# A language-model tower on one core: other PSUM banks for the token keys, the last FFN chunk alone done block by block, the first token queries moved to the end of a sequence, and a reordered prologue

## The chip, the cores and the metric

The kernel runs on one core of one Trainium2 chip. The metric is the device time of one execution in microseconds. A core has TensorE (PE, which has a queue of its own for weight loads, PEld), VectorE (DVE), ScalarE (ACT), GpSimd (POOL) and SyncE (SP), which issues the DMAs here. PSUM, to which TensorE writes, has eight banks of 128 x 512 float32.

## The reference, cut to what matters

Four sequences (rows of `x`) of 512 token numbers under 256 go through three stages; each later stage takes the layer norm of what went before and adds its result to it.

```python
# token stage (T = 512, V = 256)
e = one_hot(idx, V)
K = (tril(v[rel]) @ e) @ Wk.T;  Q = e @ Wq.T
h = where(causal, Q @ K.T, 0) @ (e @ Wv.T) + 0.001
# attention stage: 16 heads of 16
q, k, v = split(layernorm(h) @ qkv_w.T + qkv_b)
h = h + softmax(q @ k.T / 4) @ v @ out_w.T + out_b
# FFN stage: 1024 hidden, with low-rank terms made from rows 1 to 16 of x itself
x = layernorm(h)
m1, m2 = outer products of the even and the odd ones of x's rows 1 to 16
h = h + gelu(x @ W1.T + scale * x @ m1.T + b1) @ W2.T + scale * (...) @ m2.T + b2
```

## The kernel before

**Two halves.** Most products are made from numbers split into a high half (`_h`, rounded to fp32r) and a low half (`_l`, the rest): ScalarE copies the high half out of PSUM, VectorE subtracts it to get the low half, and TensorE then needs three passes (high by high, high by low, low by high) into one bank.

**Sequences in a loop.** A prologue takes sequence 0 through the token stage, its projections, and the first head group's row maxima. Then `sequence(b, True)` runs three times in a hardware loop and `sequence(3, False)` once. Each engine has its own instruction stream, written out in order; the streams meet only at counting semaphores (`wait("name", k)` waits for the k-th count of this sequence, `wait_next` for that of the next one). Within a pass of the loop, the work of the next sequence is woven in: its token stage into the attention of this one, and its first 18 row maxima into the FFN.

**Row maxima.** The softmax needs the largest score of each row, 64 blocks of 128 rows per sequence. `scores_for_max` (L975) has TensorE write one block of scores (128 x 512) to a bank, and `max_of` (L648) has VectorE reduce it. Blocks 0 to 15 (`MG` = 16) belong to the first head group. In the loop these use bank 5 alone, so block n waits until VectorE has reduced block n-1; in the prologue they use three banks.

**The top of a pass (TensorE).** `qg_product` (L877) makes the token queries in four parts, `ev_product` (L896) the token values in four, `mix_product` (L886) the token keys in two, in banks 0 and 1. Between them come single blocks of scores. Then TensorE waits for `mix_l` (both low halves of the keys, L572), because the first transposed scores (`scoresT_block`, L1021) go to banks 0, 1 and 2. Sixteen steps of four transposed scores follow, ScalarE exponentiates each (L476), and `weigh_values` (L1034) multiplies by the values.

**The FFN (TensorE).** The 1024 hidden units go in eight chunks k of 128. `up` (L1200, six matmuls) and `up_low` (L1204) make a chunk, ScalarE applies Gelu (L519) and copies the high half (L513), and VectorE's `hidden_low` (L809) makes the low half. Then `down(k, i)` (L1209, three matmuls of 128 x 272) adds it into token block i, for i = 0 to 3. `hidT` holds two chunks, so the high half of chunk k waits until `down` of chunk k-2 is done. For k = 0 to 5 TensorE's order is: scores 2k, `down(k)`, scores 2k+1, then (k below 4) `up(k+4)` and `up_low`. Chunks 6 and 7 are done block by block, each block preceded by one block of scores. VectorE's order is: low half of k, maxima 2k and 2k+1.

**The end of a pass.** Per token block, VectorE copies the low-rank part out of the sum (L821) and adds the rest to `h` (L825). TensorE makes the next sequence's third and fourth query-key product (`qk_product`, L956), turns the maxima (L982) and the low-rank rows (L1262), makes scores 16 and 17, waits for `low2_l` (L835) and ends with four small products (L1273).

**The prologue.** GpSimd splits weights (L338), fills `v_ext`, the two stacks (L345, L346) and the small selectors (L348 to L350) with constants, takes two inverse deviations (L356) and makes the low halves of the FFN weights (L365). VectorE makes low halves of the other weights (`weight_low`, L559), one-hot rows (L539, L543), the norm (`apply_norm`, L609), and fills the selectors with tiny casts (L684 to L687). SyncE moves queries and keys into the stacks (L260, L265), and ScalarE's third query-key copy (L430) waits until both first stacks have landed (`first_used`).

Of the kernel before, what the change touches and what calls it, by code (L numbers as in the profile page):

```python
# [30 lines left out]
LEAD = MG + 8  # L31
EARLY = MG + 2
# [15 lines left out]
def tower_kernel(nc, A):  # L48
    ctx = ExitStack()
    with ctx:  # L50
# [72 lines left out]
        def f32(ap):  # L123
            return ap.bitcast(F32)
# [41 lines left out]
        QG, EV, MIX = (0, 1, 0, 1), (0, 1, 2, 3), (0, 1)  # L166
        ATT_FIRST, TOK_FIRST = (2, 3, 0, 1), (2, 3)
# [6 lines left out]
        def max_bank(n, first=False):  # L174

            if n < MG:
                return 4 + n % 3 if first else 5
            return 5 + n % 2 if n < LEAD else 3 + n % 3

        def scoresT_bank(n):  # L180
# [26 lines left out]
            hid_sum=8, gelu_made=8, hid_h=8, hid_l=8, hid_used=6, sum_done=4, out_made=2)  # L207
# [111 lines left out]
        def _(pool):  # L319
# [42 lines left out]

            for n, (stage, w, part) in enumerate(FFN_STAGE):
# [173 lines left out]
        def _(dve):  # L537
# [28 lines left out]
            for n in (0, 1):  # L566
                weight_low(n)

# [96 lines left out]
            weight_low(2)  # L665
# [15 lines left out]
            weight_low(3)  # L681
            dve.wait_ge(sel_zeroed, 4)
            for g in (0, 32):
                dve.tensor_copy(sel1[0][:, g:g + 4], ident[:, 1:9:2]).then_inc(sel_made, 1)  # L684
                dve.tensor_copy(sel2[0][:, SHIFTS + g:SHIFTS + g + 4], ident[:, 9:17:2]).then_inc(sel_made, 1)
            dve.tensor_copy(sel1[1][:, 64:68], ident[:, 1:9:2]).then_inc(sel_made, 1)
            dve.tensor_copy(sel2[1][:, SHIFTS + 64:SHIFTS + 68], ident[:, 9:17:2]).then_inc(sel_made, 1)  # L687
            dve.reduce_max(token_of[:, :], ident[0:LR, 0:LR].rearrange("p (g i) -> p i g", i=4), axis=AX.X)\
                .then_inc(sel_made, 1)
# [8 lines left out]
            def sequence(b, more):  # L698
# [56 lines left out]
                for i in range(2):  # L755
                    apply_norm(xn, h, i).then_inc(S["h_normed"], 1)
                wait("rows_h", 1)
# [566 lines left out]
```

## Time and profile before

| | |
|---|---|
| median of three runs | 558.62 us (557.69 to 559.38) |
| the profiled execution's own time | 558.71 us |
| its span in the trace | 557.0 us |
| TensorE busy | 480.9 us, 86% of the span |
| VectorE / ScalarE / GpSimd busy | 340.6 / 256.9 / 72.6 us |
| mean granted TensorE clock | 0.93 of full speed |

Times in the trace count from the span's start. The first pass of the loop begins with the token queries at 77.00 us, the second at 199.90, so a pass is 122.9 us. A TensorE matmul of 512 columns that follows another starts 0.23 us after it at full clock (2.4 GHz) and 0.43 us after it at a granted clock of 0.50 (1.2 GHz). Busy time overlaps between engines; what an engine costs is seen in the waits of the engine that sets the end.

### The profile page before, as it was taken

The page shows a single profiled execution, that of the slowest core. Times are in us where ns is not written, and L with a number is a line of the kernel's source. Part 1 is how long each engine was busy: PE and PEld are TensorE (multiplying, and loading weights), DVE is VectorE, ACT ScalarE, POOL GpSimd, SP SyncE. Part 2 cuts the span into 40 slices and gives each one's busy share as a digit, 9 for nine tenths or more (in the row PEclk, how much of TensorE's full clock was granted, in tenths as well). Part 3 has the DMA queues.
Part 4 walks back from the last instruction along what each step waited for, and adds up shares of the span by engine and source line. Part 5 has one row for each costly group of instructions (what it writes and reads, how often), then busy time and mean ns, then how long its engine had stood idle before and what let it go on. Part 6 is the DMA issues. An engine that isn't in the chain of part 4 may idle for free.

```text
span 557.0 us, 7979 instructions
## 1 busy us (share of the span) xinstructions
PE 480.9 (86%) x2584; PEld 334.3 (60%) x2584; DVE 340.6 (61%) x708; ACT 256.9 (46%) x473; POOL 72.6 (13%) x86
## 2 busy tenths in 40 slices
PE   4838388999999788999999879999998789995994
PEld 2726155556768674566777765465777655533793
DVE  2385467775565668774665678865665777713424
ACT  1601035666543256666533247666443236683331
POOL 4863000001010040001010220001010310000200
PEclk9977669999999889999999889999999858999899
DMA  7304430400061022300160042200160053000001
GB/s 227 141 1 65 49 52 7 59 2 2 20 102 14 1 67 33 55 1 0 43 89 0 0 88 39 27 1 0 47 85 0 1 95 57 4 2 1 1 0 39
DMA packets 14836, 21.12 MB, mean 38 GB/s; under 512 B 3168, under 2 KB 7136, under 8 KB 14816
## 3 DMA queue, kind: packets, MB, share of 16 engines
q1 hardware_dynamic: 14816, 20.87, 20.8%
q8 instruction: 11, 0.18, 0.1%
q14 instruction: 9, 0.07, 0.1%
HBM read 5.92 MB, written 2.10 MB: 14 GB/s over the span
## 4 chain that ended last, share of the span: by engine, by line
issue 45%; PE 37%; DVE 6%; POOL 5%; DMA 3%; ACT 3%; SPq 1%; DVEq 0%; POOLq 0%
PE bank L1209 9%; PE bank L1200 9%; PE bank L975 4%; PE bank L1021 3%; PE bank L1034 2%; POOL rstd L356 2%; POOL w_l L365 2%; PE bank L956 2%; DVE hot L809 1%; PE bank L1204 1%; POOL h L374 1%; PE bank L1184 1%; DMA q_stack<-qk_l 1%; PE bank L859 1%; PE bank L938 1%
## 5 line engine op out<-in xcount | busy, mean ns | idle before, releaser
L648 DVE TENSOR_REDUCE row_max<-bank 128x1 f32<-128x512 f32 x256 | 164.7, 684 | 75.0 <-PE bank L975 74.9
L476 ACT ACTIVATE probs<-bank 128x512 f32<-128x512 f32 x256 | 136.5, 601 | 81.2 <-PE bank L1021 80.6
L975 PE MATMUL bank<-k_stack,q_stack 80*128 80x512 f32 x256 | 112.2, 454 | 22.7 <-DVE row_max L648 11.0
L1021 PE MATMUL bank<-q_stack,k_stack 98*128 98x512 f32 x256 | 102.8, 436 | 5.2 <-DVE tokT_l L572 4.4
L1021 PEld LDWEIGHTS bank<-q_stack,k_stack 98*128 98x128 f32 x256 | 47.0, 194 | 65.1 <-ACT probs L476 34.8
L975 PEld LDWEIGHTS bank<-k_stack,q_stack 80*128 80x128 f32 x256 | 52.8, 208 | 43.2 <-DVE row_max L648 21.9
L1034 PE MATMUL bank<-probs,v_ext 128*32 128x512 f32 x512 | 69.0, 612 | 0.7 <-ACT probs L476 0.7
L1209 PE MATMUL bank<-w_h,hot 128*128 128x272 f32 x256 | 57.9, 302 | 2.0 <-DVE hot L809 2.0
L356 POOL TENSOR_TENSOR rstd<-var_eps,minus_half 128x2 f32<-128x2 f32 (+1 forms) x12 | 11.3, 942 | 300.5 <-DVE var_eps L599 300.5
L1209 PEld LDWEIGHTS bank<-w_h,hot 128*128 128x128 f32 x256 | 45.4, 200 | 4.0 <-DVE hot L809 1.7
L513 ACT ACTIVATE hot<-probs 128x512 fp32r<-128x512 f32 x32 | 20.2, 631 | 48.5 <-PE bank L1209 48.3
L1209 PE MATMUL bank<-w_l,hot 128*128 128x272 f32 x128 | 38.4, 300 | 0.0
L809 DVE TENSOR_TENSOR hot<-probs,hot 128x512 fp32r<-128x512 f32 x32 | 21.7, 685 | 15.5 <-ACT hot L513 15.5
L387 POOL TENSOR_TENSOR h<-h,b_row 128x256 f32<-128x256 f32 x16 | 11.4, 738 | 120.5 <-PE bank L1209 101.4
L1209 PEld LDWEIGHTS bank<-w_l,hot 128*128 128x128 f32 x128 | 25.9, 202 | 1.7
L1200 PE MATMUL bank<-xT_h,w_h 128*128 128x512 f32 x64 | 22.7, 430 | 2.3 <-ACT probs L519 1.3
L519 ACT ACTIVATE probs<-bank,b_col 128x512 f32<-128x512 f32 x32 | 21.5, 673 | 5.5 <-PE bank L1204 5.5
L626 DVE TENSOR_TENSOR xT_l<-bank,xT_h 128x512 fp32r<-128x512 f32 x16 | 10.6, 686 | 21.7 <-ACT xT_h L425 21.7
L430 ACT ACTIVATE qk_h<-bank,qk_bias 128x512 fp32r<-128x512 f32 x16 | 10.8, 683 | 28.0 <-PE bank L956 14.5
L1034 PEld LDWEIGHTS bank<-probs,v_ext 128*32 128x32 f32 x512 | 10.1, 108 | 19.1 <-ACT probs L476 9.5
L1200 PE MATMUL bank<-xT_h,w_l 128*128 128x512 f32 x64 | 20.5, 402 | 0.0
L632 DVE SCALAR_TENSOR_TENSOR qk_l<-bank,qk_bias,qk_h 128x512 fp32r<-128x512 f32 x16 | 11.9, 746 | 13.7 <-ACT qk_h L430 13.6
(173 smaller groups left out, 747.3 us busy)
## 6 DMA issues: line engine op xcount, KB each, us to landing
k_stack<-qk_h SPq DMA_DIRECT2D x32, 128.0 KB, 4.2
q_stack<-qk_h SPq DMA_DIRECT2D x32, 128.0 KB, 5.0
k_stack<-qk_l SPq DMA_DIRECT2D x16, 128.0 KB, 3.8
q_stack<-qk_l SPq DMA_DIRECT2D x16, 128.0 KB, 5.3
out_dram<-h SPq DMA_DIRECT2D x16, 128.0 KB, 1.7
probs<-in_idx_dram SPq DMA_DIRECT2D x5, 256.0 KB, 3.3
probs<-in_wqkvT_dram SPq DMA_DIRECT2D x1, 768.0 KB, 6.7
probs<-in_w2T_dram SPq DMA_DIRECT2D x1, 768.0 KB, 9.0
```

The source lines that it names most:

```text
L356: pool.tensor_tensor(rstd[:, first:last], var_eps[:, first:last], minus_half[:, first:last], ALU.pow)\
L476: act.activation(probs_ring[:, s % PROBS, i, :], bank[scoresT_bank(n)], ACT.Exp, scale=float(HD) ** -0.5).then_inc(S["exped"], 1)
L513: act.activation(hidT[0][:, k % RING, :], gelu[:, k % GELUS, :], ACT.Copy).then_inc(S["hid_h"], 1)
L519: act.activation(gelu[:, k % GELUS, :], bank[UP[k % 3]], ACT.Gelu, bias=b1_col[:, k:k + 1])\
L632: dve.scalar_tensor_tensor(out=qk[1][:, n % 2, :], in0=bank[QK[n]], scalar=qk_bias[:, f:f + 1], in1=f32(qk[0][:, n % 2, :]), op0=ALU.add, ...
L648: dve.reduce_max(row_max[:, g % 2, at:at + 1], bank[max_bank(n, first)], axis=AX.X)\
L809: dve.tensor_tensor(hidT[1][:, k % RING, :], gelu[:, k % GELUS, :], f32(hidT[0][:, k % RING, :]), ALU.subtract).then_inc(S["hid_l"], 1)
L975: pe.matmul(bank[max_bank(n, first)], q_stack[0:80, g % SLOTS, at + P * i:at + P * (i + 1)], k_stack[0:80, g % SLOTS, at:at + T], start=Tr ...
L1021: pe.matmul(bank[scoresT_bank(n)], k_stack[0:STK, g % SLOTS, T * i + P * kb:T * i + P * (kb + 1)], q_stack[0:STK, g % SLOTS, T * i:T * (i ...
L1034: last = pe.matmul(bank[6][VW * i:VW * (i + 1), :], v_ext[:, kb, GH * g + i, :], probs_ring[:, s % PROBS, i, :], start=(kb == 0), stop=(kb ...
L1200: pe.matmul(bank[UP[k % 3]], w1[a][:, j, P * k:P * (k + 1)], xT[c][:, j, :], start=(c == 0 and a == 0 and j == 0), stop=False)
L1209: last = pe.matmul(bank[SUM[i]][:, 0:WX], hidT[a][:, k % RING, P * i:P * (i + 1)], w2[c][:, k, :], start=(k == 0 and n == 0), stop=(k == N ...
```

## The change

It has five parts. (1) The keys (`MIX`) go to banks 2 and 3; in the prologue the attention and token banks are permuted to suit. `mix_product` then waits for token values 3 and 4 to be copied out. In a pass, transposed scores 0 and 1 no longer wait for the keys, score 2 waits for the first low half and the following blocks of scores for both. (2) Only chunk 7 is done block by block. TensorE issues scores 0 before `up(3)`, scores 2k ahead of `down(k)`, and scores 2k+1 after `down(k)`, or for k = 4, 5, 6 in its middle. VectorE's order becomes maxima 2k-1 and 2k, then the low half of k; maximum 15 comes ahead of the block-by-block end. From block 10 on scores use banks 4 and 5 in turn. (3) `qg_product` of the first half of the queries for the sequence after moves from the top of a pass to the end of the one before, ahead of the wait for `low2_l`. (4) VectorE's `qk_low` of product 1 moves up by a stage. (5) In the prologue, GpSimd fills the selectors before the stacks and makes the low FFN weights only once all of `v_ext` is made; VectorE makes all low weights and fills the selectors at the start, and its `qk_low` 2 and 3 come after the tenth and eleventh maximum.

```diff
-        QG, EV, MIX = (0, 1, 0, 1), (0, 1, 2, 3), (0, 1)
-        ATT_FIRST, TOK_FIRST = (2, 3, 0, 1), (2, 3)
+        QG, EV, MIX = (0, 1, 0, 1), (0, 1, 2, 3), (2, 3)
+        ATT_FIRST, TOK_FIRST = (0, 1, 2, 3), (0, 1)
...
-                return 4 + n % 3 if first else 5
+                return 4 + n % 3 if first else 5 if n < ONE_BANK else 4 + n % 2
...
-            pool.memset(f32(q_stack[0:MAXROW, :, :]), 0.0).then_inc(stacks_set, 1)
-            pool.memset(f32(k_stack[0:STK, :, :]), 1.0).then_inc(stacks_set, 1)
             for c in range(2):
                 pool.memset(f32(sel1[c][:, :]), 0.0).then_inc(sel_zeroed, 1)
                 pool.memset(f32(sel2[c][:, :]), 0.0).then_inc(sel_zeroed, 1)
                 pool.memset(f32(w2[c][:, :, D:WX]), 0.0).then_inc(ffn_set, 1)
+            pool.memset(f32(q_stack[0:MAXROW, :, :]), 0.0).then_inc(stacks_set, 1)
+            pool.memset(f32(k_stack[0:STK, :, :]), 1.0).then_inc(stacks_set, 1)
...
+            first("v_made", NT)
             for n, (stage, w, part) in enumerate(FFN_STAGE):
...
-            for n in (0, 1):
+            for n in range(len(SPLITS)):
                 weight_low(n)
+            dve.wait_ge(sel_zeroed, 4)
+            for g in (0, 32):
+                dve.tensor_copy(sel1[0][:, g:g + 4], ident[:, 1:9:2]).then_inc(sel_made, 1)
+                dve.tensor_copy(sel2[0][:, SHIFTS + g:SHIFTS + g + 4], ident[:, 9:17:2]).then_inc(sel_made, 1)
...
-            for n in (2, 3):
-                qk_low(first, n)
             for n in range(MG):
+                if n in (10, 11):
+                    qk_low(first, n - 8)
                 max_of(first, n, True)
...
-                for k in range(NH):
+                if more:
+                    max_of(wait_next, 0)
+                hidden_low(0)
+                for k in range(1, NH):
+                    if more:
+                        for n in (2 * k - 1, 2 * k):
+                            max_of(wait_next, n)
                     hidden_low(k)
-                    if more and k < NH - 2:
-                        for n in (2 * k, 2 * k + 1):
-                            max_of(wait_next, n)
+                if more:
+                    max_of(wait_next, MG - 1)
...
+            def first_queries(wait):
+                wait("hotT_made", ND)
+                for part in range(2):
+                    qg_product(wait, 0, part)
...
                     for i in range(GH):
+                        if more and (s, i) == (0, 2):
+                            wait_next("mix_l", 1)
                         scoresT_block(s, i)
-                        more_scores(1)
+                        if more and (s, i) == (0, 2):
+                            wait_next("mix_l", ND)
+                        if s or i >= 2:
+                            more_scores(1 if s else 2)
...
+                next_scores(0)
                 up(3)
                 up_low(3)
...
-                for k in range(NH - 2):
-                    next_scores(2 * k)
+                for k in range(NH):
+                    if k:
+                        next_scores(2 * k)
                     wait("hid_h", k + 1)
                     wait("hid_l", k + 1)
                     for i in range(NT):
+                        if i == 2 and NH - AHEAD <= k < NH - 1:
+                            next_scores(2 * k + 1)
                         last = down(k, i)
...
                     if k + AHEAD < NH:
+                        next_scores(2 * k + 1)
                         up(k + AHEAD)
                         up_low(k + AHEAD)
-                wait("hid_l", NH)
-                for i in range(NT):
-                    next_scores(2 * NH - 4 + i)
-                    for k in (NH - 2, NH - 1):
-                        last = down(k, i)
-                    last.then_inc(S["sum_done"], 1)
...
                     scores_for_max(b, 1, MG + 1)
+                    first_queries(seq_waits(pe, b, 2))
                 wait("low2_l", 1)
```

## Rows read from the trace of the kernel before

**Rows 1.** TensorE's waits, 200 to 323 us: us in total, times, longest.
```profile
PE bank L975 <- DVE hot L809: 2.1, 1, 2.1
PE bank L1273 <- DVE ev_pool L835: 1.9, 1, 1.9
PE bank L1021 <- DVE tokT_l L572: 1.5, 1, 1.5
PE bank L975 <- DVE row_max L648: 0.8, 1, 0.8
```

**Rows 2.** Timeline of TensorE, chunk 2: start, us, instruction, count.
```profile
172.56 0.40 PE L975 MATMUL bank<-k_stack,q_stack 80*128 80x512 f32 x1
...
174.28 0.40 PE L975 MATMUL bank<-k_stack,q_stack 80*128 80x512 f32 x1
...
176.16 0.40 PE L975 MATMUL bank<-k_stack,q_stack 80*128 80x512 f32 x1
```

**Rows 3.** Timeline of VectorE, the same stretch, with idle before.
```profile
174.71 0.69 DVE L648 TENSOR_REDUCE row_max<-bank 128x1 f32<-128x512 f32 x1 [1.03 <-PE bank L975]
175.32 0.68 DVE L809 TENSOR_TENSOR hot<-probs,hot 128x512 fp32r<-128x512 f32 x1
```

**Rows 4.** Timeline of TensorE, end of the chunks and of the pass.
```profile
183.38 0.36 PE L1209 MATMUL bank<-w_h,hot 128*128 128x272 f32 x1 [0.20 <-DVE hot L809]
...
187.42 0.50 PE L975 MATMUL bank<-k_stack,q_stack 80*128 80x512 f32 x1 [2.06 <-DVE hot L809]
...
193.33 0.40 PE L956 MATMUL bank<-tokT_h,wqkvT_h 128*128 128x512 f32 x1
...
199.22 0.89 PE L1273 MATMUL bank<-ev_pool 80*128 80x256 f32 x4 [1.92 <-DVE ev_pool L835]
...
203.78 0.51 PE L896 MATMUL bank<-wvT_h,hot 128*128 128x256 f32 x2
```

**Rows 5.** Busy us by stretch (first TensorE); the clock follows POOL.
```profile
182.50:185.90 3.40, 2.48 (x14) 1.86 (x14) 1.91 (x4) 1.14 (x3) 0.00 (x0) 1.00 0.00 0
185.90:189.40 3.50, 1.95 (x11) 1.65 (x12) 2.76 (x7) 1.40 (x2) 0.00 (x0) 1.00 0.00 0
189.40:192.80 3.40, 3.40 (x15) 3.21 (x14) 2.32 (x7) 0.00 (x0) 0.00 (x0) 0.50 0.02 5
...
199.60:203.00 3.40, 3.40 (x12) 2.67 (x11) 2.92 (x5) 1.20 (x2) 0.00 (x0) 0.51 0.15 50
```

**Rows 6.** Prologue timeline, VectorE and GpSimd: norm and low weights.
```profile
32.94 2.27 POOL L356 TENSOR_TENSOR rstd<-var_eps,minus_half 128x2 f32<-128x2 f32 x1 [1.31 <-DVE var_eps L599]
34.44 0.41 DVE L609 TENSOR_SCALAR probs<-tok,mean_var,rstd 128x256 f32<-128x256 f32 x1
...
35.05 2.34 POOL L365 TENSOR_TENSOR w_l<-h,w_h 128x1024 fp32r<-128x1024 f32 x1
37.47 2.43 DVE L609 TENSOR_SCALAR probs<-tok,mean_var,rstd 128x256 f32<-128x256 f32 x1
...
43.16 1.26 POOL L365 TENSOR_TENSOR w_l<-attT,w_h 128x512 fp32r<-128x512 f32 x1
```

**Rows 7.** Prologue timeline of all engines, other instructions.
```profile
14.79 5.26 POOL L345 MEMSET q_stack<- 96x6144 f32 x1
19.99 5.24 POOL L346 MEMSET k_stack<- 98x6144 f32 x1
19.92 0.69 DVE L572 TENSOR_TENSOR tokT_l<-bank,tokT_h 128x512 fp32r<-128x512 f32 x1 [8.08 <-ACT tokT_h L417]
...
40.04 1.94 PE L938 MATMUL bank<-one_r,probs 128*128 128x128 f32 x8 [9.26 <-DVE probs L609]
...
52.08 0.76 DVE L638 TENSOR_TENSOR v_ext<-bank,v_bias 128x256 f32<-128x256 f32 x2 [0.64 <-PE bank L859]
...
65.23 9.64 DVE L648 TENSOR_REDUCE row_max<-bank 128x1 f32<-128x512 f32 x16
```

**Rows 8.** VectorE's one-hot beside GpSimd's, end of a pass.
```profile
195.14 0.61 DVE L539 TENSOR_SCALAR hot<-probs,row_id 128x512 fp32r<-128x512 int32 x1
194.36 1.12 POOL L391 TENSOR_SCALAR hot<-iota_free,idx_now 128x256 fp32r<-128x256 f32 x1
```

**Rows 9.** Last sequence, timeline of TensorE.
```profile
545.92 0.40 PE L1209 MATMUL bank<-w_h,hot 128*128 128x272 f32 x1 [1.44 <-DVE hot L809]
```

More of the change, by code:

```diff
@@ L31 @@
 LEAD = MG + 8
+ONE_BANK = 10
 EARLY = MG + 2
@@ L664, in _ @@
                 tok_stats(first, half)
-            weight_low(2)
             for half in range(2):
@@ L756, in sequence @@
                     apply_norm(xn, h, i).then_inc(S["h_normed"], 1)
+                if more:
+                    qk_low(wait_next, 1)
                 wait("rows_h", 1)
@@ L781, in sequence @@
                 if more:
-                    qk_low(wait_next, 1)
                     for i in range(2):
@@ L881, in mix_product @@
             def mix_product(wait, j):
-                wait("ev_made", j + 1)
+                wait("ev_made", ND + j + 1)
                 wait("hot_made", NT)
@@ L926, in _ @@
                 mix_product(first, j)
-            first("ev_made", NT)
             for k in range(NT):
@@ L967, in scores_for_max @@
                 g, hd, i = n // MG, n // NT % GH, n % NT
-                buffers = 1 if n < MG and not first else 2 if MG <= n < LEAD else 3
+                buffers = 3 if first or n >= LEAD else 1 if n <= ONE_BANK or n == MG else 2
                 if n >= buffers:
@@ L993, in _ @@
                 value_products(half)
-            first("qk_l", 1)
+            first("qk_l", 2)
             for n in (2, 3):
@@ L1003, in _ @@
                 scores_for_max(0, 0, n)
+            def first_queries(wait):
+                wait("hotT_made", ND)
+                for part in range(2):
+                    qg_product(wait, 0, part)
+            first_queries(seq_waits(pe, 0, 1))
             pe.wait_ge(split_l, ND + len(SPLITS))
@@ L1056, in sequence @@
                 if more:
-                    wait_next("hotT_made", ND)
-                    for j in range(ND):
-                        for part in range(2):
-                            qg_product(wait_next, j, part)
-                        more_scores(1)
+                    more_scores(1)
+                    for part in range(2):
+                        qg_product(wait_next, 1, part)
+                    more_scores(1)
                     for i in range(NT):
@@ L1216, in next_scores @@
                             wait("even2_made", 1)
+                        if n == ONE_BANK:
+                            wait("gelu_made", NH - 2)
                         scores_for_max(b, 1, n)
@@ L1240, in sequence @@
                     for i in range(NT):
+                        if i == 2 and NH - AHEAD <= k < NH - 1:
+                            next_scores(2 * k + 1)
                         last = down(k, i)
[L1242 to L1243 removed]
+                        if k == NH - 1:
+                            last.then_inc(S["sum_done"], 1)
+                    if k < NH - 1:
+                        last.then_inc(S["hid_used"], 1)
                     if k + AHEAD < NH:
+                        next_scores(2 * k + 1)
                         up(k + AHEAD)
                         up_low(k + AHEAD)
[L1248 to L1253 removed]
                 if more:
+                    next_scores(MG - 1)
                     qk_product(2)
```

23 lines of the change are left out of this document (6 added, 17 removed).

## The prediction

> **What bounds the kernel now.** I read the page's busy shares first: TensorE is the busiest engine at 86% of the span, with VectorE at 61% far behind. I then asked for TensorE's waits over one pass, since the three passes of the loop repeat. A pass of 122.9 us holds four waits of note [rows 1]: 2.1 us for the low halves of chunks 6 and 7, 1.9 us for the low-rank low half, 1.5 us for the low halves of the keys, 0.8 us for a row maximum. Everything else in the pass is TensorE's own work, so a wait added on TensorE costs its full length and a wait filled gives it back. The busy table by stretch shows a second price [rows 5]: after the stretch with the 2.1 us wait the granted clock fell from 1.00 to 0.50 (2.4 to 1.2 GHz) for 3.4 us, and after the 1.9 us wait again. At 0.50 a matmul takes twice its time, so each fall costs half its length, 1.7 us. After 182.5 to 185.9, in which TensorE was busy for 2.48 us of 3.4, it did not fall; before the falls it was busy for 1.95 of 3.5.
>
> **The chunk stage, where the change speaks against itself.** Today a period of a chunk takes 3.60 us, with two blocks of scores, one `down`, one `up` [rows 2], and TensorE does not wait in it. The reason is in VectorE's order: the low half of chunk k comes before maximum 2k. A block of scores starts at 174.28, its maximum at 174.71, the next low half at 175.32, and that ends at 176.00 [rows 2, 3]. In the new order VectorE takes maximum 2k and only then the low half of k, while TensorE issues scores 2k immediately before `down(k)`, which needs that low half. So scores, maximum, low half and `down` become a chain: 0.43 from the scores' start to the maximum's, 0.61 to the low half, 0.68 for it, 1.72 in all. TensorE resumes 0.14 us after the instruction it waits for (37.47 + 2.43 = 39.90, and the transposes start at 40.04) [rows 6, 7]. Its scores fill 0.23 of the 1.86, so it waits 1.63 us, once for each k from 1 to 7. Chunk 0 is spared, as scores 0 now lie ahead of `up(3)`. Behind the waiting `down` stand the next scores, the next `up`, and through them ScalarE's Gelu.
>
> From the start of `down(0)` to the end of the last `down`, at full clock: four periods of 3.60 make 14.4; four waits for k = 1 to 4 make 6.5; then three periods of one `down` (172.56 to 174.28 less one score, 1.50) with two scores (0.47) and a wait (1.63), 10.8, and 0.15 for scores 10, which wait for maximum 9; the last `down` 1.5. That is 33.35. Today the same stretch runs from 165.6 (scores 4 at 172.56, less two periods, plus one score of 0.23) to 193.33 [rows 2, 4], 27.75 with the 2.1, 0.8 and 0.2 waits and one fall of the clock in it. So **+5.6 per pass** before any new fall.
>
> **The clock in it.** A wait of 1.63 us lies between the 1.5 us wait after which the clock held and the 1.9 after which it fell [rows 1, 5]. Below, the cost is none; above, all 21.8 us of TensorE's work in the stretch at half clock, 21.8 more. In the last three periods TensorE would be busy for 1.97 of 3.60 us, which is the row before a fall (1.95 of 3.5); in the first four for 3.6 of 5.2, but with the whole 1.63 in one piece. I take five and a half falls of the length seen, 1.7 each: **+9.35 per pass**.
>
> **Around it, per pass.** Scores 0 ahead of `up(3)` use a gap that is there: -0.2. The end is next. After the last `down`, maximum 15 now comes ahead of the four copies and additions, which no longer overlap the downs, so the low-rank transposes come some 1.3 us later (0.43 + 0.61 for the maximum, 0.3 for copies that no longer overlap a `down`) and `low2_l` with them (7.2 us after the last `down`, where it is 5.9 today, 193.33 to 199.22 [rows 4]). Four query matmuls (0.93) move ahead of that wait. What remains behind it at full clock is four small products (0.47), two scores (0.47) and four query matmuls (0.93), so the token values start 9.1 after the last `down`, today 10.45 (203.78 less 193.33) with a fall of the clock in it. The gain is 1.35; I take **-1.2**, as a wait of about 1.1 us remains. `first_queries` waits for one-hot rows that VectorE has finished by then: nothing. At the keys, two transposed scores (0.46) and earlier exponentials go into the 1.5 us wait, and `mix_product` may wait 0.1 for the values: **-0.7** with the smoother restart (between -0.4 and -1.5). `qk_low` 1 moves into a VectorE gap of 0.8 us where its 0.66 us fit, and brings the stack DMAs of the next sequence some 3.9 us ahead; without it scores 0 could not start 2 us earlier. SyncE's queue keeps its order.
>
> Sum per pass: 5.6 + 9.35 - 0.2 - 1.2 - 0.7 = 12.85, three passes **+38.6**. The last sequence has no scores: there `down(6)` fills the 1.44 us wait [rows 9], **-1.1** as 0.3 comes back at the copies.
>
> **The prologue.** Today each of VectorE's last two norm operations is held for the length of one GpSimd low-weight operation: it takes 2.30 to 2.43 us where the first took 0.41, and ends with that operation [rows 6]. GpSimd's deviation (2.27 us) was held by a VectorE subtraction in turn. With both moved away, the norm ends near 34.6 instead of 39.9, less 0.3 for the keys that wait longer for the values: the transposes come 5.2 us earlier. But the low weights now start when `v_ext` is made (52.84 less 5.2, [rows 7]) and run for the 9.4 us from 35.05 to 44.42 [rows 6], beside six one-hot operations of VectorE that are held in the same way, one for each. VectorE is free at about 57.9 and begins its maxima there, not at 65.23; with two `qk_low` (0.7 each) among them they end 5.9 us earlier.
>
> Against that stand the selectors' casts. VectorE reaches them at about 16.2 us (GpSimd's last high half is done at 13.8, and the low halves of 1,536 and 512 columns take 1.75 and 0.68), when GpSimd is filling the stacks for 5.26 and 5.24 us [rows 7]. No row has such a pair. If a fill holds a cast as a low-weight operation holds a norm, one cast gets through between the fills and one after them; the keys' low half starts near 26.9 and not at 19.92, 6.7 later than without, and the prologue comes out at 0.8 longer than today. If it doesn't (GpSimd's one-hot held VectorE's for only 0.61 against 0.48 [rows 8]), it is 5.9 shorter; if the one-hot rows aren't held either, 11.4 shorter. A norm operation is a plain operation with one input from SBUF, as a cast is, so I take **+0.8**.
>
> The Trainium skill, SBUF — State Buffer, section "Who interferes with whom", states that a VectorE copy, cast or `tensor_scalar` in a two-port mode and a GpSimd instruction take the shared port pair exclusively, whichever starts first holding it for the whole instruction. For the norm operations the trace agrees; for a cast beside a fill no run here shows it. By that rule the prologue ends at +0.8, and without it at -5.9.
>
> **Total.** Against the profiled execution's own 558.71 us (span 557.0; the median of the runs is 558.62, so no correction): 558.7 + 38.6 - 1.1 + 0.8 = **597**.
>
> **Rivals and chances.** Forecast with the casts held, 590 to 610: 0.48. The same with the casts not held, 585 to 595 (597 - 6.7 = 590): 0.20.
>
> *The clock holds, or falls once or twice a pass.* For it speaks the 1.5 us wait it survived. With no fall: 3 x (5.6 - 0.2 - 1.2 - 0.7) = 10.5, so 569; with two falls a pass, 579: 0.18.
>
> *The clock stays at 0.50 through the stage.* 21.8 in place of 9.35 a pass: 634; part of the way 612 to 634: 0.06.
>
> *The low half is ready when `down(k)` asks, and it gets faster.* The place is VectorE's step from scores 2k to low half k. The 2.1, 0.8 and 0.2 us waits and a fall go (4.8), with 0.2, 1.35 and 0.7: 7.0 a pass, less seven waits of whatever length remains. It decides at 1.0 us per chunk: under that, and without falls, the kernel gets faster. With none and the full prologue gain, 558.7 - 21 - 1.1 - 5.9 = 531. Against it stand the three durations of the chain, 1.72 us [rows 2, 3]: 0.06.
>
> *The waits only change places and nothing moves*, within 0.3%, about what a measurement of this kernel can tell from no change: 0.02.
>
> The range 574 to 610 holds the first two and two thirds of the third. Slower 0.92, same 0.02, faster 0.06.
>
> **What the profile after would show.** TensorE waiting for the low halves of L809 about seven times a pass, 1.6 us each; the time from one `down` to the next 5 to 7 us; clock 0.50 in several stretches of the chunk stage; no wait before the token keys' scores over 1.1 us; 1.1 us before the four small products; in the prologue norm operations of 0.41 us and two selector casts of about 5 us. Wrong it would be if TensorE doesn't wait ahead of `down`, or if the clock holds at 1.00 through a stage with such waits.

## The result and the profile after

The changed kernel takes 578.3 us, the median of four runs (573.55 to 581.52), against 558.15 for the kernel before on the same chip (four runs, 557.36 to 559.38). The ratio is 1.0347 with a 95% interval of 1.0305 to 1.0388: **slower**, by 20 us. The forecast was 597 with a range of 574 to 610. The sign came as forecast and the time lies inside the range; the step from the kernel before was forecast almost twice as large as it came. Ratios here and below leave out executions that lie more than 1.5% above the fastest of their kernel.

The profiled execution after took 581.52 us, span 579.2, mean granted clock 0.934; before it was 558.71, 557.0 and 0.93. First the page's busy shares: us, share of the span, instructions.

```profile
PE 487.5 (84%) x2588; PEld 332.2 (57%) x2588; DVE 354.0 (61%) x708; ACT 258.3 (45%) x473; POOL 71.5 (12%) x86
```

TensorE is busy for 6.6 us more in a span that is 22.2 longer. So 15.6 of it is new waiting. TensorE's waits from 90 to 220 us, one pass, say where (us in total, times, longest; to be read against [rows 1]).

```profile
PE bank L1223 <- DVE hot L812: 10.3, 7, 1.5
PE bank L1291 <- DVE ev_pool L841: 1.0, 1, 1.0
PE bank L1279 <- DVE attT L827: 0.9, 1, 0.9
...
PE bank L980 <- DVE tokT_l L584: 0.7, 1, 0.7
```

Seven waits of 1.47 us for the low halves have taken the place of those of 2.1 and 0.2, and of the 0.8 for a row maximum. The low-rank low half is waited for 1.0 instead of 1.9, after a new 0.9 for the copies ahead of its transposes (L1279), and the keys 0.7 instead of 1.5. TensorE's timeline answers [rows 2, 4]: start, us, instruction, count, idle just before it.

```profile
167.67 0.36 PE L1223 MATMUL bank<-w_h,hot 128*128 128x272 f32 x1
...
171.12 0.39 PE L980 MATMUL bank<-k_stack,q_stack 80*128 80x512 f32 x1
...
172.98 0.36 PE L1223 MATMUL bank<-w_h,hot 128*128 128x272 f32 x1 [1.47 <-DVE hot L812]
...
176.42 0.39 PE L980 MATMUL bank<-k_stack,q_stack 80*128 80x512 f32 x1
...
178.28 0.36 PE L1223 MATMUL bank<-w_h,hot 128*128 128x272 f32 x1 [1.47 <-DVE hot L812]
...
200.26 0.37 PE L1223 MATMUL bank<-w_h,hot 128*128 128x272 f32 x1 [1.47 <-DVE hot L812]
201.85 0.40 PE L980 MATMUL bank<-k_stack,q_stack 80*128 80x512 f32 x1
...
204.62 0.63 PE L1279 MATMUL bank<-one_r,attT 128*80 128x128 f32 x4 [0.86 <-DVE attT L827]
...
209.04 0.73 PE L1291 MATMUL bank<-ev_pool 80*128 80x256 f32 x4 [1.01 <-DVE ev_pool L841]
...
211.19 0.50 PE L902 MATMUL bank<-wvT_h,hot 128*128 128x256 f32 x2
```

The reader is to see three distances. From the scores at 171.12 to the `down` at 172.98 are 1.86 us, and from 176.42 to 178.28 again: the chain scores, maximum, low half, `down`. The chunk stage from the first `down` at 167.67 to the end of the last at 201.85 takes 34.18 us, where it was 27.75. From there to the token values (L902 at 211.19) are 9.34 us, where they were 10.45.

The same two ends of the stage in the second and third pass, the start of the first `down` and of the instruction behind the last:

```profile
295.77 0.36 PE L1223 MATMUL bank<-w_h,hot 128*128 128x272 f32 x1
...
332.31 0.40 PE L980 MATMUL bank<-k_stack,q_stack 80*128 80x512 f32 x1
...
426.24 0.36 PE L1223 MATMUL bank<-w_h,hot 128*128 128x272 f32 x1
...
461.71 0.39 PE L980 MATMUL bank<-k_stack,q_stack 80*128 80x512 f32 x1
```

That is 36.54 and 35.47 us, with seven waits of 1.47 us in each, as in the first.

The busy table by stretch (TensorE, weight load, VectorE, ScalarE, GpSimd, then the granted clock, as in [rows 5]) shows 34.2 or 34.3 us up to the end of the three chunk stages, and after them the stretches of the passes at half clock, the first with the stretch ahead of it.

```profile
167.70:201.90 34.20, 23.86 (x140) 19.78 (x140) 13.86 (x21) 8.75 (x15) 0.00 (x0) 1.00 0.01 2
298.00:332.30 34.30, 23.96 (x124) 19.58 (x124) 13.66 (x21) 7.72 (x13) 0.00 (x0) 0.90 0.00 0
427.50:461.80 34.30, 23.95 (x131) 19.64 (x131) 13.87 (x21) 8.16 (x13) 0.00 (x0) 0.95 0.00 0
86.60:90.00 3.40, 2.64 (x10) 1.38 (x9) 2.81 (x5) 2.40 (x6) 0.00 (x0) 1.00 0.02 5
90.00:97.00 7.00, 7.00 (x21) 3.51 (x21) 4.35 (x8) 3.54 (x7) 0.00 (x0) 0.51 0.00 1
322.10:328.90 6.80, 5.33 (x22) 4.64 (x20) 2.67 (x4) 2.12 (x3) 0.00 (x0) 0.51 0.00 0
451.80:455.20 3.40, 3.19 (x14) 2.57 (x12) 0.87 (x2) 0.60 (x1) 0.00 (x0) 0.52 0.00 0
```

The clock held at 1.00 through the whole first chunk stage with its seven waits. In the second it was at 0.50 for 6.8 us and in the third for 3.4, where the forecast had five and a half such stretches of 3.4, 18.7 us, in each stage. So what the prediction had named as a sign of being wrong, a stage with such waits at 1.00, is there in the first pass. The clock fell once where nothing had been forecast: at 90.0, among the first transposed scores.

The prologue, start, us, instruction, count and idle (against [rows 6, 7]):

```profile
16.15 5.23 POOL L351 MEMSET q_stack<- 96x6144 f32 x1
16.50 10.08 DVE L574 CAST sel_h<-one_r 128x4 fp32r<-128x4 f32 x1
21.32 5.22 POOL L352 MEMSET k_stack<- 98x6144 f32 x1
...
39.95 0.73 DVE L621 TENSOR_SCALAR probs<-tok,mean_var,rstd 128x256 f32<-128x256 f32 x2
...
53.35 3.00 DVE L543 TENSOR_SCALAR hot<-probs,row_id 128x512 fp32r<-128x512 int32 x2
53.52 2.55 POOL L369 TENSOR_TENSOR w_l<-h,w_h 128x1024 fp32r<-128x1024 f32 x1 [12.59 <-DVE v_ext L650]
56.27 7.39 DVE L547 TENSOR_SCALAR hot<-iota_free,idx_col 128x256 fp32r<-128x256 f32 x4
...
63.59 6.05 DVE L660 TENSOR_REDUCE row_max<-bank 128x1 f32<-128x512 f32 x10
...
76.67 1.05 PE L883 MATMUL bank<-hot,g_mat_h 128*128 128x512 f32 x2
```

A cast of four elements a partition is held for 10 us, from 16.50 to 26.58, just after the end of the second stack fill (26.54). Later two one-hot operations take 3.00 us and four take 7.39 while GpSimd makes the low weights. The first token queries, which the changed kernel makes ahead of the loop, start at 76.67 us, at 77.00 before.

**The account.** One instruction, the first turn of the row maxima, marks each pass in both traces: at 74.93, 194.72, 317.66 and 440.53 before, at 74.60, 203.48, 333.93 and 463.34 after. From mark to mark the first stretch grew from 119.8 to 128.9 us, the second from 122.9 to 130.45, the third from 122.9 to 129.4; what follows the last mark shrank from 116.45 to 115.9, what precedes the first by 0.33. (An end of a pass lies in the second, third and last stretch, none in the first.) What the falls cost in the chunk stages is read from the lengths of the stages: 36.54 and 35.47 less the 34.18 of the first make 2.4 and 1.3 us. For the fall at 90.0 half of TensorE's busy time there stands as an estimate, 3.5.

| us | forecast | measured |
|---|---|---|
| prologue | +0.8 | -0.3 |
| marks 1 to 2, without new falls | +4.7 | +5.6 |
| marks 2 to 3 and 3 to 4, the same | +3.5 each | +5.15, +5.2 |
| new falls of the clock | +28.05 | +7.2 |
| after the last mark | -2.3 | -0.55 |
| sum | +38.3 | +22.3 |

The last sum is, to rounding, the 22.2 by which the two spans differ. The profiled execution is the slowest of the four; the others lie up to 8 us lower, the lowest (573.55) with a mean clock of 0.945 over the run where the profiled one has 0.934.

### The profile page after: what moved, and what is told of

It is laid out like the page before. It is cut to its first block, busy times and chain, and to the rows that moved or that the text cites. A ratio compares the mean times of both kernels' runs of the same rounds, so it can differ in the third digit from the quotient of the medians.

```text
span 579.2 us, 7998 instructions
## 1 busy us (share of the span) xinstructions
PE 487.5 (84%) x2588; PEld 332.2 (57%) x2588; DVE 354.0 (61%) x708; ACT 258.3 (45%) x473; POOL 71.5 (12%) x86
## 4 chain that ended last, share of the span: by engine, by line
issue 42%; PE 33%; DVE 11%; POOL 5%; DMA 3%; ACT 2%; SPq 2%; DVEq 1%; POOLq 0%
PE bank L1223 10%; PE bank L1214 8%; PE bank L980 4%; PE bank L1034 3%; DVE hot L812 3%; PE bank L1047 2%; DVE sel_h L574 2%; POOL rstd L358 2%; POOL w_l L369 2%; PE bank L961 2%; DMA probs<-in_woT_dram 1%; POOL h L378 1%; PE bank L943 1%; PE bank L865 1%; PE bank L1198 1%
## 5 line engine op out<-in xcount | busy, mean ns | idle before, releaser
L1223 PE MATMUL bank<-w_h,hot 128*128 128x272 f32 x256 | 59.0, 305 | 31.0 <-DVE hot L812 30.9
L980 PEld LDWEIGHTS bank<-k_stack,q_stack 80*128 80x128 f32 x256 | 52.6, 208 | 38.7 <-DVE row_max L660 18.7
L358 POOL TENSOR_TENSOR rstd<-var_eps,minus_half 128x2 f32<-128x2 f32 (+1 forms) x12 | 9.8, 819 | 285.8 <-DVE var_eps L611 285.8
L1214 PE MATMUL bank<-xT_h,w_h 128*128 128x512 f32 x64 | 22.2, 422 | 1.3 <-ACT xT_h L429 1.0
L1047 PEld LDWEIGHTS bank<-probs,v_ext 128*32 128x32 f32 x512 | 10.2, 109 | 19.6 <-ACT probs L480 9.5
L1214 PE MATMUL bank<-xT_h,w_l 128*128 128x512 f32 x64 | 20.5, 402 | 0.0
L1214 PE MATMUL bank<-xT_l,w_h 128*128 128x512 f32 x64 | 19.7, 399 | 0.0
```

Source lines behind the costliest of these rows:

```text
L358: pool.tensor_tensor(rstd[:, first:last], var_eps[:, first:last], minus_half[:, first:last], ALU.pow)\
L980: pe.matmul(bank[max_bank(n, first)], q_stack[0:80, g % SLOTS, at + P * i:at + P * (i + 1)], k_stack[0:80, g % SLOTS, at:at + T], start=Tr ...
L1047: last = pe.matmul(bank[6][VW * i:VW * (i + 1), :], v_ext[:, kb, GH * g + i, :], probs_ring[:, s % PROBS, i, :], start=(kb == 0), stop=(kb ...
L1214: pe.matmul(bank[UP[k % 3]], w1[a][:, j, P * k:P * (k + 1)], xT[c][:, j, :], start=(c == 0 and a == 0 and j == 0), stop=False)
L1223: last = pe.matmul(bank[SUM[i]][:, 0:WX], hidT[a][:, k % RING, P * i:P * (i + 1)], w2[c][:, k, :], start=(k == 0 and n == 0), stop=(k == N ...
```

## The experiments

### The order of VectorE alone

```diff
                     if more:
-                        for n in (2 * k - 1, 2 * k):
-                            max_of(wait_next, n)
+                        max_of(wait_next, 2 * k - 1)
                     hidden_low(k)
+                    if more:
+                        max_of(wait_next, 2 * k)
```

> The changed kernel with one thing different: in the chunk stage VectorE takes maximum 2k-1, then the low half of chunk k, then maximum 2k. Theory (a chain of scores, maximum, low half, down): TensorE's seven waits of 1.47 us ahead of down vanish from the three passes, the chunk stage falls from 34.2 to about 23.5 us a pass, and the time from 578 to about 543 to 548 us, below the kernel before. Rival (the low half is late for another reason, ScalarE's high half or the ring of two chunks): the waits stay at 1 us or more in most chunks and the time stays above 565 us.

Measured: 547.07 us (546.7 to 554.86, four runs) beside 558.74, ratio 0.9839 (0.9763 to 0.9915). That is 31 us under the changed kernel by one maximum that comes after the low half instead of before. TensorE's waits for the chunks over its whole run:

```profile
PE bank L1224 <- ACT hot L517: 2.0, 6, 0.5
PE bank L1224 <- DVE hot L812: 1.4, 3, 0.5
```

The 21 waits of 1.47 us, 30.9 us in all, have shrunk to 3.4 (27.5 less), and no chunk stage has a fall of the clock (3.7 less): 31.2 of the 34.2 us between the spans of the two profiled executions (579.2 and 545.0); the medians differ by 31.2. From mark to mark it takes 119.05, 118.45 and 118.4 us. So the new order of two operations on VectorE is more than the whole loss, and what remains of the change makes the kernel faster than before, by 0.9 to 2.4%.

### The chunk stage alone, in the kernel before

Parts 2 and 4 of the change, put into the kernel before, with its keys, its queries and its prologue (of the edit, VectorE's side of the chunks is shown).

```diff
-                for k in range(NH):
-                    hidden_low(k)
-                    if more and k < NH - 2:
-                        for n in (2 * k, 2 * k + 1):
+                if more:
+                    max_of(wait_next, 0)
+                hidden_low(0)
+                for k in range(1, NH):
+                    if more:
+                        for n in (2 * k - 1, 2 * k):
...
+                    hidden_low(k)
+                if more:
+                    max_of(wait_next, MG - 1)
```

> The kernel before the change with the chunk part of it alone (score banks 4 and 5, scores 0 ahead of up(3), the new order of maxima and low halves, only chunk 7 block by block, and the earlier low half of product 1 that scores 0 need). Theory (this part alone makes the kernel slower): seven waits of 1.47 us a pass, chunk stage 34.2 us where it was 27.75, the end of a pass 0.5 to 1.5 us later, less 1.1 us in the last sequence: 578 to 586 us. Rival (the slowdown needs the other parts too): below 570 us.

Measured: 579.0 us (578.76 to 587.55, four runs), ratio 1.0428 (1.0367 to 1.0489); the median is 21 us above the 557.97 of the kernel before. Its waits over the whole run:

```profile
PE bank L1214 <- DVE hot L811: 30.9, 21, 1.5
```

The same 21 waits of the same length, and the clock stays at 1.00 through all three chunk stages. The loss needs nothing of the other parts, and no fall of the clock in the stage either.

### The queries, the keys and the prologue, each alone

Part 3 in the kernel before:

```diff
+            def first_queries(wait):
+                wait("hotT_made", ND)
+                for part in range(2):
+                    qg_product(wait, 0, part)
+            first_queries(seq_waits(pe, 0, 1))
...
-                    for j in range(ND):
-                        for part in range(2):
-                            qg_product(wait_next, j, part)
-                        more_scores(1)
+                    more_scores(1)
+                    for part in range(2):
+                        qg_product(wait_next, 1, part)
+                    more_scores(1)
+                    first_queries(seq_waits(pe, b, 2))
                 wait("low2_l", 1)
```

> The kernel before the change with one part of it: the first half of the next token queries moved to the end of a sequence, ahead of the wait for the low-rank low half. Theory: the 1.9 us wait shrinks to about 1.0, the clock no longer falls after it, and each of three passes gets 2.4 to 2.9 us shorter: 550 to 552 us. Rival (the clock falls all the same): 1.0 to 1.2 us a pass, 555 us.

Measured: 550.82 us (549.44 to 557.58, seven runs), ratio 0.9902 (0.9865 to 0.9938). From mark to mark it takes 119.2, 119.8 and 119.7 us. In the three passes the low-rank low half is now waited for 1.0 us and not 1.9, and no fall of the clock is left in them, not even after the wait at the chunks' end, which is unchanged:

```profile
187.48 0.49 PE L975 MATMUL bank<-k_stack,q_stack 80*128 80x512 f32 x1 [2.06 <-DVE hot L809]
...
192.43 0.40 PE L956 MATMUL bank<-tokT_h,wqkvT_h 128*128 128x512 f32 x1
...
198.32 0.74 PE L1280 MATMUL bank<-ev_pool 80*128 80x256 f32 x4 [1.00 <-DVE ev_pool L835]
```

The busy table of this kernel by stretch shows the clock there:

```profile
186.00:190.00 4.00, 2.50 (x14) 1.98 (x14) 3.26 (x7) 1.35 (x2) 0.00 (x0) 1.00 0.00 0
...
194.00:200.00 6.00, 5.00 (x26) 3.96 (x25) 4.76 (x9) 3.27 (x7) 3.44 (x4) 1.00 0.00 0
```

In the kernel before, a wait of the same 2.06 us that ended at 187.42 [rows 4] was followed by half clock from 189.4 [rows 5]. The same instructions and the same wait, 0.06 us apart, and the clock did the opposite. The 7 us of this part are thus the shorter wait at the end of each pass and the falls that did not come. The pair also sizes such a fall: from the scores behind that wait to the end of the last `down` are 5.91 us before (187.42 to 193.33) and 4.95 here (187.48 to 192.43), so the 3.4 us at half clock cost 0.96 and not 1.7.

Part 1 in the kernel before:

```diff
-        QG, EV, MIX = (0, 1, 0, 1), (0, 1, 2, 3), (0, 1)
-        ATT_FIRST, TOK_FIRST = (2, 3, 0, 1), (2, 3)
+        QG, EV, MIX = (0, 1, 0, 1), (0, 1, 2, 3), (2, 3)
+        ATT_FIRST, TOK_FIRST = (0, 1, 2, 3), (0, 1)
...
-                    wait_next("mix_l", ND)
-                    wait_next("ev_made", NT)
+                        if more and (s, i) == (0, 2):
+                            wait_next("mix_l", 1)
```

> The kernel before the change with one part of it: the token keys in banks 2 and 3. Theory: the 1.5 us wait shrinks to about 0.7 in each of three passes, 2 to 2.5 us in all: 556 us. Rival (four blocks of scores bunched behind the keys, or a fall of the clock in the first steps of attention as in the changed kernel's first pass, cost as much): 558 to 562 us.

Measured: 558.5 us (556.82 to 562.91, twelve runs), ratio 1.0007 (0.9984 to 1.003). TensorE's wait for the keys went from 1.5 to 0.7 us in each pass:

```profile
PE bank L974 <- DVE tokT_l L572: 2.0, 3, 0.7
```

From mark to mark it takes 119.3, 123.3 and 123.1 us, where before took 119.8, 122.9 and 122.9: of 0.8 us less waiting a pass nothing is left in the second and third. The falls of the clock lie elsewhere (189.4 and 199.6 are gone, one of 6.8 us stands at 212.8); whether they took up the gain, no run tests. The prologue also comes out longer by this part: the first mark is at 76.43 and not at 74.93.

Part 5 in the kernel before; its edit is the one that stands in the diff of the change for the prologue (the fills' order, `first("v_made", NT)`, the casts and low weights at the start).

> The kernel before the change with the prologue part of it alone. Theory (gain at the norm, loss at the casts and the one-hot rows, as worked out ahead): the loop begins within 1.5 us of where it does before, and the total is 556 to 560 us. Rival (falls of the clock fall otherwise into the first pass, as the start of the loop has moved): 560 to 565 us.

Measured: 557.39 us (556.12 to 557.97, ten runs), ratio 0.9987 (0.997 to 1.0003): nothing that can be told from no change. What is held in the prologue, and costs what the norm gains, is taken up below (fills and casts, low weights and one-hot rows).

The parts alone add up to +13 by their medians (-7 queries, +0.5 keys, -1 prologue, +21 chunks) and to +18 by their ratios (-5.5, +0.4, -0.7, +23.9); together they made +20 and +19. With four to seven runs each of the two that count, spread over 8 and 9 us, no interplay of the parts has to be looked for, nor is one excluded.

### A longer chain: where the clock gives way

The reduction of maximum 2k is done twice, into a tile that nobody reads, so that the low half comes later and nothing else changes. First at full width (512), then at half (256).

```diff
+        twice = sb("twice", [P, NH])
...
-                        for n in (2 * k - 1, 2 * k):
-                            max_of(wait_next, n)
+                        max_of(wait_next, 2 * k - 1)
+                        wait_next("scores", 2 * k + 1)
+                        dve.reduce_max(twice[:, k:k + 1], bank[max_bank(2 * k)], axis=AX.X)
+                        max_of(wait_next, 2 * k)
                     hidden_low(k)
```

> The changed kernel with 0.61 us more in the chain of each chunk: VectorE reduces the block of scores 2k twice (the first result goes to a spare column), and only then makes the low half. Theory (the wait of 1.47 us is too short for the clock to fall in most chunks): TensorE's wait grows to about 2.08 us per chunk, as long as the one after which the clock fell before the change; seven times 0.61 in three passes are 13 us, and falls of the clock come on top, so the total grows by 20 to 45 us over the changed kernel, with a granted clock of 0.50 in several stretches of each chunk stage. Rival (the length of a wait alone doesn't bring the clock down here): the clock stays at 1.00 in the chunk stages and the total grows by 13 us, to about 591 us.

Measured: 612.21 us (604.35 to 616.57, four runs), ratio 1.0849 (1.0799 to 1.09). One of the 21 waits on TensorE's timeline, in the profiled execution of 616.55:

```profile
176.47 0.36 PE L1226 MATMUL bank<-w_h,hot 128*128 128x272 f32 x1 [2.07 <-DVE hot L813]
```

The chain grew by 0.6 us, 21 times: 12.6 us of added wait, which from 578.3 makes 591. It took 604 to 617. The mean granted clock over the run was 0.88 to 0.90, where the changed kernel had 0.934 to 0.945.

> The changed kernel with 0.34 us more in the chain of each chunk: the first of the two reductions of block 2k takes half its columns. The wait ahead of down grows from 1.47 to about 1.8 us; 21 times 0.34 make 7 us. Theory (falls of the clock set in between a wait of 1.47 and one of 2.08 us, and grow in number with it): at 1.8 us there are some falls in most chunk stages, and the total is 590 to 603 us. Rival (the clock holds at 1.8 us as at 1.47): 584 to 588 us. Second rival (it falls as with 2.08): above 603 us.

Measured: 606.55 us (600.87 to 607.53, six runs), ratio 1.0879 (1.0845 to 1.0913). Waits from 100 to 215 us, then the busy table by stretch:

```profile
PE bank L1226 <- DVE hot L813: 12.6, 7, 1.8
```

```profile
167.60:171.00 3.40, 1.59 (x10) 1.14 (x9) 1.62 (x3) 0.00 (x0) 0.00 (x0) 1.00 0.00 0
171.00:174.40 3.40, 3.40 (x14) 3.01 (x13) 0.69 (x1) 1.21 (x2) 0.00 (x0) 0.51 0.00 0
174.40:177.80 3.40, 1.59 (x8) 1.03 (x8) 1.62 (x3) 0.00 (x0) 0.00 (x0) 0.98 0.01 2
177.80:181.20 3.40, 3.40 (x16) 3.11 (x15) 0.63 (x1) 1.05 (x2) 0.00 (x0) 0.52 0.00 0
181.20:184.60 3.40, 1.60 (x7) 1.02 (x6) 1.69 (x4) 0.15 (x1) 0.00 (x0) 0.98 0.00 0
184.60:188.00 3.40, 3.39 (x14) 3.31 (x15) 0.00 (x0) 0.42 (x1) 0.00 (x0) 0.52 0.00 0
```

The seven waits are 1.8 us each (the first two rows of them read 1.81), 0.34 more than in the changed kernel: 7 us over 21, which makes 585. It took 606.6, and the other 21 go with the clock (0.886 to 0.907 over the six runs): it falls in every chunk stage, three times in the 20.4 us shown, and returns and falls again; the three stages have about four, six and three such stretches. With waits of 1.47 us in the same places the three stages had none, two and one in the changed kernel and none at all with the chunk stage alone. So the picture of the forecast, many falls and a clock that comes back between them, is real, and with waits of 1.8 us it is there in every stage. That the full-width repeat, with 5.6 us more of waiting, has a ratio within the same interval was not followed further.

### The prologue's held operations

```diff
+            pool.wait_ge(sel_made, 7)
             pool.memset(f32(q_stack[0:MAXROW, :, :]), 0.0).then_inc(stacks_set, 1)
```

> The changed kernel, but GpSimd fills the two stacks only when VectorE's seven selector operations are done. Theory (each fill holds a VectorE cast for its whole length): the casts take 0.16 us each, the low halves of the keys end near 23 us and not at 27.8, TensorE's transposes start near 36.5 us and not at 41.4, and the total falls by about 5 us. Rival (the prologue's end is set by the stack DMAs and the one-hot rows, and the time gained ahead of them is lost again): the transposes are earlier but the first token queries of the loop start within 1.5 us of 76.7 us. A second rival: the casts are slow by themselves, and nothing moves.

Measured: 578.19 us (574.14 to 582.19, four runs), ratio 1.0331 (1.0256 to 1.0406). The casts and the norm on VectorE's timeline:

```profile
15.93 0.16 DVE L575 CAST sel_h<-one_r 128x4 fp32r<-128x4 f32 x1
...
33.27 0.73 DVE L622 TENSOR_SCALAR probs<-tok,mean_var,rstd 128x256 f32<-128x256 f32 x2
```

A cast takes 0.16 us and not 10.08, and the norm starts at 33.27 and not at 39.95. The token queries start 6.7 us earlier (69.96), and the total is that of the changed kernel: its trace shows half clock from 83.6 for 10.2 us, from 189.4 for 6.8, from 319.1 for 13.7 and from 452.2 for 6.8, 37.5 us against the 17.0 of the changed kernel in the same part. The last three of these lie in the chunk stages, with the same 21 waits of 1.47 us (30.9 in all). The longest of them, from the busy table:

```profile
319.10:332.80 13.70, 10.75 (x41) 9.38 (x40) 4.47 (x7) 2.12 (x3) 0.83 (x2) 0.50 0.00 0
```

So with waits of one and the same length the three stages had about two, four and two stretches of 3.4 us at half clock here, where the changed kernel had none, two and one. The wait's length does not decide it alone.

```diff
-            first("v_made", NT)
+            first("hot_made", 2 * NT)
```

> The changed kernel, but GpSimd makes the low FFN weights only when the one-hot rows of the second sequence are made. Theory (each of the four GpSimd operations holds one of VectorE's one-hot operations): the six one-hot operations take 2 us and not 10.4, VectorE's maxima start with the first scores near 58 us and not at 63.6, and the total falls by 4 to 6 us. Rival: the maxima then wait for ScalarE's third query-key copy or for the scores, and the total moves by less than 1.5 us.

Measured: 577.36 us (575.5 to 583.42, four runs), ratio 1.0359 (1.0287 to 1.043). VectorE's timeline:

```profile
53.42 0.88 DVE L543 TENSOR_SCALAR hot<-probs,row_id 128x512 fp32r<-128x512 int32 x2
54.21 1.14 DVE L547 TENSOR_SCALAR hot<-iota_free,idx_col 128x256 fp32r<-128x256 f32 x4
59.14 6.07 DVE L660 TENSOR_REDUCE row_max<-bank 128x1 f32<-128x512 f32 x10 [3.80 <-PE bank L980]
```

The six one-hot operations take 2.0 us where they took 10.4. But the maxima, now early, wait 3.80 us for their scores, so 4.07 of it reaches the token queries (72.60). In the profiled executions 3.3 of it are left at the end (spans 575.9 and 579.2), though a stretch of 10.2 us at half clock stands at 86.8 where the changed kernel has one of 7.0. The medians differ by 0.9 us, and the runs of each kernel spread over 8, so the total does not tell whether the 4 us are gained.

### All three, and one maximum later

The three edits (VectorE's order, the fills after the casts, the low weights after the one-hot rows) together:

> The changed kernel with all three orders set: the low half between the two maxima, the stacks filled after the selector casts, the low FFN weights after the one-hot rows. Theory (three separate chains): no wait ahead of down; the prologue 6.7 us shorter by the fills and up to 4.5 us by the one-hot rows; 547.1 less 6.7 less 4.5 gives 536 us, within 4 us for the clock. Rival (the prologue's gain is spent on falls of the clock in the passes, as it was with the fills alone): 541 to 547 us.

Measured: 538.18 us (534.14 to 539.14, four runs) beside 557.97, ratio 0.9632 (0.9592 to 0.9672). The token queries start at 65.66, 11.0 earlier than in the changed kernel.

Then maximum 15 comes after the third block's copies, since 0.9 us were still waited for ahead of the low-rank transposes:

```diff
-                if more:
-                    max_of(wait_next, MG - 1)
                 for i in range(NT):
+                    if more and i == NT - 1:
+                        max_of(wait_next, MG - 1)
                     wait("sum_done", i + 1)
```

> The kernel with all three orders set, and maximum 15 taken after three of the four token blocks' copies and additions instead of ahead of all four. Theory (at the end of a pass VectorE's order is on the path too): the 0.9 us wait ahead of the low-rank transposes goes, everything behind it in three passes comes 0.9 to 1.1 us earlier, 3 us in all: 535 us. Rival (the transposes of the maxima then wait for maximum 15, or the wait ahead of the four small products grows by as much): within 1 us of the kernel with all three orders.

Measured: 536.32 us (532.73 to 537.22, six runs), ratio 0.9601 (0.957 to 0.9631). Its longest waits from 90 to 205 us:

```profile
PE bank L1293 <- DVE ev_pool L843: 1.0, 1, 1.0
PE bank L1173 <- DVE xn L622: 0.7, 1, 0.7
```

The 0.9 us are gone from the trace; the intervals of the two ratios overlap, so the time does not tell them apart. This version has the lowest median of all, 22 us under the kernel before.

## Why the prediction was wrong in its size

- **TensorE bound, a wait in its path costs its length.** Right. Taking away 27.5 of the 30.9 us of waits, and with them the falls in the chunk stages, gave 31 us.
- **The chain.** Right: 1.86 or 1.87 us from the scores to `down` in six of the seven chunks, as worked out, and 1.98 in the other (190.92 to 192.90). The wait itself reads 1.47 where 1.63 was written, since the trace counts it from the end of the scores (0.39 us) and the prediction from 0.23 us after their start. The stage at full clock came to 34.18 and not 33.35, 0.8 a pass more.
- **"I take five and a half falls of the length seen, 1.7 each: +9.35 per pass."** This is the step that failed, the mis-sized term of the sum. Three stretches of 3.4 us stood in the three chunk stages (0, 2 and 1), and cost 3.7 us instead of 28, with another 3.5 at 90.0. Both factors were too large: one stretch a pass and not five and a half, and 1.2 to 1.3 us for each (0.96 for one in the kernel before) and not 1.7. The prediction put the wait at 1.63, between the 1.5 after which the clock had held and the 1.9 after which it had fallen, and chose by TensorE's busy time. But those two are waits as the trace counts them; counted like them its own chain of 1.86 leaves 1.46, on the side of the row that held. That alone would not have made the forecast safe. The same 1.47 us came with no fall at all (the chunk stage alone), with three (the changed kernel) and with eight (the later fills), and at 1.8 us falls stand in every stage. Within a stage the waits and the work between them are the same in every pass, and the falls were not, so a number of falls could only be given as a range. The rival "the clock holds, or falls once or twice a pass", with 569 to 579, is what happened; it had been given 0.18. That the time fell inside its bounds is in part luck, as the three stretches between the marks grew by 5.2 to 5.6 us without the falls where 3.5 to 4.7 were summed.
- **The end of the pass.** Right at full clock: forecast 9.1 us from the last `down` to the token values, measured 9.34, and 7.2 to `low2_l`, measured 7.19, with a wait of 1.0 there where 1.1 was forecast. That part of the delay shows as a wait of 0.86 ahead of the transposes was not named. The sum counted this gain three times, and it comes twice: behind the third pass no token queries or values follow, so nothing moves out from behind the wait, and the delay stands. The four small products start 5.54 us after the last mark (463.34 to 468.88), where it was 4.49 (440.53 to 445.02). That is 1.05 lost where 1.2 was counted as gained, so after the last mark only 0.55 of the 2.3 came. The 0.2 for scores 0 ahead of `up(3)` was not read off by itself.
- **The keys.** The wait shrank by 0.8, as forecast; alone it brought nothing that could be measured.
- **The prologue.** The casts are held, as taken, and so are the one-hot rows. The detail was wrong: not one cast between the fills and one after, but all of them behind both fills (16.50 to 26.58). The loop starts 0.33 us earlier and not 0.8 later. The Trainium skill, SBUF — State Buffer, section "Who interferes with whom", says that whichever engine issues first keeps the shared port pair for its whole instruction. As the prediction applied it, a cast waiting since the first fill gets through before the second; the trace agrees with the holding, but shows the cast held by both fills, for 10.08 us, and the measurement decides.

What stays open: why one fall comes at 90.0, after a stretch with a single wait of 0.7 us and TensorE busy for 2.64 us of 3.4, when before the change it held after a stretch with 2.48 of 3.4 [rows 5]; why a wait of 2.06 us is followed by a fall in one kernel and not in another; and why the same 21 waits of 1.47 us bring none, three or eight stretches at half clock.

## What to carry to other kernels

When a block of scores, its maximum, another operation of VectorE and the matmul that needs it come in this order on two engines, count the chain from issue to issue: here a maximum moved ahead of a low half made 1.86 us, 21 times, and putting it behind gave back more than the whole loss. A forecast should carry the falls of the clock as a separate term with its own wide bounds: it was forecast at 28 us here and came at 7, and the same waits in another version brought more than twice as many falls. When a wait is compared with a row of the trace, both have to be counted from the same point, the end of the instruction ahead. And a part that shows a shorter wait in the trace, as the keys do, has not made the kernel faster until its passes are shorter.

## What the runs showed of the hardware

- The granted clock does not follow from the length of a wait alone. A wait of 2.06 us with the same instructions around it, ending at 187.42 in one kernel and 187.48 in another, was followed by 0.50 in the first and 1.00 in the second. With seven waits of 1.47 us it was at 0.50 for 0, 6.8 and 3.4 us of the three chunk stages in the changed kernel, for 6.8, 13.7 and 6.8 us with the later fills, and never with the chunk stage alone; with seven of 1.8 us it fell several times in each.
- A stretch of 3.4 us at 0.50 cost 1.2 to 1.3 us in the chunk stages with such waits and 0.96 us at the end of the chunks in the kernel before, less than half its length.
- A gain of 6.7 us in the prologue was gone in the total while the chunk stages held the long waits (spans 579.6 and 579.2), with 20.5 us more at half clock in the passes. Together with the second edit, and beside the better order, which leaves short waits only, 9 us of 11 were kept by the medians (547.07 to 538.18).
- A cast of 128 x 4 elements, 0.16 us alone, was held for 10.08 us by two memsets of GpSimd in a row; with the memsets after it, it took 0.16 us.
